# Output products of the last two chunks ordered by expert, the last chunk's as three float32r products

### What is the reference?

```python
logits = x @ gate_w.T
topk_vals, topk_idx = jax.lax.top_k(logits, TOP_K)          # 2 of 8 experts
w = jax.nn.softmax(topk_vals, axis=-1)
comb = jnp.zeros((n, E), x.dtype).at[jnp.arange(n)[:, None], topk_idx].add(w)
g = jnp.einsum('nh,ehm->enm', x, Wg)
u = jnp.einsum('nh,ehm->enm', x, Wu)
eo = jnp.einsum('enm,emh->enh', jax.nn.silu(g) * u, Wd)
y = jnp.einsum('ne,enh->nh', comb, eo)
y = y + jax.nn.silu(x @ sWg) * (x @ sWu) @ sWd
...
x = x + gb * y
```

### Which lines change?

In c6 and c7 the output products are ordered by expert block: for each block all four token tiles, so that block 0 can start before the last blocks are weighed. All tiles accumulate at once, in c6 in the two `yo` banks, in c7 in `yo[0]` (tiles 0 and 1), `yo[1]` (tile 2) and `mm[1]` (tile 3).
In c7 both factors are also split into a leading part, rounded to float32r, and its rest. ScalarE makes the leading parts, VectorE the rests, and TensorE makes three float32r products, leading times leading, leading times rest and rest times leading, instead of one float32 product. The residual of c7 is added tile by tile, and its store is in three pieces rather than two. The split tensors lie over memory that is free by then (`arg`, `mixed`, `kv`).

```diff
@@ -94,10 +94,13 @@
 
         x_in = [sb(f"x_in{h}", [P, TT, H]) for h in range(3)]
         hT = [sb(f"hT{h}", [P, KH, CH + 1]) for h in range(2)]
+        mixed_at = -(-nc.sbuf_base // 32) * 32
         mixed = sb("mixed", [P, 3, KH, CH])
+        kv_at = -(-nc.sbuf_base // 32) * 32
         kv = sb("kv", [P, 2, KH, CH])
         sgm = sb("sgm", [P, KH, CH])
         state = sb("state", [P, 3, KH, CH + 1])
+        arg_at = -(-nc.sbuf_base // 32) * 32
         arg = sb("arg", [P, 4, KH, CH])
         ev = sb("ev", [P, KH, CH])
         tmp = sb("tmp", [P, KH, CH])
@@ -121,6 +124,11 @@
         w_nat = act[:, 0:4, :].rearrange("p w (a h) -> p w a h", a=KH)
         w_up = pool_g[:, :].rearrange("p (k g n) -> p k g n", k=KH, g=2)
         sg = pool_g[:, :].rearrange("p (e n) -> p e n", e=NB)
+
+        act_h = nc.alloc_sbuf_tensor_at("act_h", [P, NB, CH], F32R, offset=arg_at)
+        act_l = nc.alloc_sbuf_tensor_at("act_l", [P, NB, CH], F32R, offset=mixed_at)
+        WdG_h = nc.alloc_sbuf_tensor_at("WdG_h", [P, NB, H], F32R, offset=kv_at)
+        WdG_l = nc.alloc_sbuf_tensor_at("WdG_l", [P, NB, H], F32R, offset=kv_at + 4 * NB * H)
 
         sel_f = tmp[0:2 * E, 0, :].rearrange("p (i n) -> p i n", i=NP)
 
@@ -152,6 +160,7 @@
             (0, 1, 2, 0, 1, 2, 3, 0, 1, 2),
             (3, 0, 1, 2, 3, 0, 1, 2, 3, 0),
         )
+        LAST_DOWN = ((yo[0], 0), (yo[0], 1), (yo[1], 0), (mm[1], 0))
         MODS = (0, 1, 3, 4, 2, 5)
         SQUARE_BANK = (mm[2], mm[3], yo[1], yo[1])
 
@@ -242,6 +251,7 @@
 
         rows_loaded = sem("rows_loaded")
         bias_done = sem("bias_done")
+        WdG_split, act_hi_done, act_lo_done = sem("WdG_split"), sem("act_hi_done"), sem("act_lo_done")
         WoG_done = sem("WoG_done")
         WdG_done = sem("WdG_done")
 
@@ -313,13 +323,13 @@
                 if n in (1, 3):
                     load_rows((n + 3) // 2)
             last = chunk(NC - 1)
-            for k in range(2):
-                sp.wait_ge(x2_done, 2 * last.n + k + 1)
-                sp.dma_start(out_chunks[last.n][:, 2 * k:2 * k + 2, :], x1[last.n % 3][:, 2 * k:2 * k + 2, :]
+            for done, t0, t1 in ((2, 0, 2), (3, 2, 3), (4, 3, 4)):
+                sp.wait_ge(x2_done, 2 * last.n + done)
+                sp.dma_start(out_chunks[last.n][:, t0:t1, :], x1[last.n % 3][:, t0:t1, :]
                              ).then_inc(stored[last.n % 3], 16)
             for h in range(3):
                 sp.wait_ge(stored[h], 16 * len([n for n in range(NC) if n % 3 == h])
-                           + (16 if last.n % 3 == h else 0))
+                           + (32 if last.n % 3 == h else 0))
 
 
         @block.gpsimd
@@ -524,6 +534,18 @@
             def comb_out(c):
                 ac.wait_ge(comb_turned, c.n + 1)
                 nc.scalar.activation(combT[0:2 * E, :], cb[0:2 * E, :], ACT.Identity).then_inc(combT_done, 1)
+
+            def down_weight_high():
+                ac.wait_ge(rw_done, NC)
+                ac.wait_ge(WdG_done, B)
+                nc.scalar.activation(WdG_h[:, :, :], WdG[:, :, :], ACT.Identity).then_inc(WdG_split, 1)
+
+            def act_high(c, e):
+                if e:
+                    ac.wait_ge(act_done, NP * c.n + e)
+                else:
+                    ac.wait_ge(prod_done, NB * c.n + 1)
+                nc.scalar.activation(act_h[:, e, :], act[:, e, :], ACT.Identity).then_inc(act_hi_done, 1)
 
             def mod_rows_out():
                 ac.wait_ge(mod_rows_mm, 1)
@@ -826,6 +848,7 @@
             silu(c6, 3)
             comb_out(c6)
             silu(c6, 4)
+            down_weight_high()
             normalise2(c7)
             affine2(c7, 0)
             affine2(c7, 1)
@@ -834,9 +857,12 @@
             silu(c7, 1)
             silu(c7, 2)
             gap_out(c7)
+            act_high(c7, 0)
             silu(c7, 3)
             comb_out(c7)
             silu(c7, 4)
+            for e in range(1, NB):
+                act_high(c7, e)
 
 
         @block.tensor
@@ -1020,16 +1046,45 @@
                     if c.half == 0:
                         pe.wait_ge(WdG_done, c.batch + 1)
 
-                if c.n == NC - 1:
-                    pe.wait_ge(x2_done, 2 * c.n - 1 + k)
-                else:
-                    pe.wait_ge(x1_done, 2 * c.n + 3 + k)
+                pe.wait_ge(x1_done, 2 * c.n + 3 + k)
                 for t in (2 * k, 2 * k + 1):
                     dst = yo[k][:, (t % 2) * H:(t % 2 + 1) * H]
                     for e in range(NB):
                         last = nc.tensor.matmul(dst, act[:, e, t * P:(t + 1) * P], WdG[:, e, :],
                                                 start=(e == 0), stop=(e == NB - 1))
                 last.then_inc(down_mm, 1)
+
+            def down_expert(c, e):
+
+                if e == 0:
+                    pe.wait_ge(prod_done, NB * c.n + 1)
+                    pe.wait_ge(x1_done, 2 * c.n + 4)
+                    pe.wait_ge(WdG_done, c.batch + 1)
+                else:
+                    pe.wait_ge(act_done, NP * c.n + e)
+                for t in range(TT):
+                    mm_t = nc.tensor.matmul(yo[t // 2][:, (t % 2) * H:(t % 2 + 1) * H],
+                                            act[:, e, t * P:(t + 1) * P], WdG[:, e, :],
+                                            start=(e == 0 and t % 2 == 0), stop=(e == NB - 1), skip_group_check=True)
+                    if e == NB - 1 and t % 2:
+                        mm_t.then_inc(down_mm, 1)
+
+            def down_last(e):
+
+                c = chunk(NC - 1)
+                if e == 0:
+                    pe.wait_ge(WdG_split, 2)
+                    pe.wait_ge(x2_done, 2 * c.n)
+                    pe.wait_ge(silu_done, NB * c.n + 4)
+                pe.wait_ge(act_lo_done, e + 1)
+                for t in range(TT):
+                    bank, at = LAST_DOWN[t]
+                    for n, (lhs, w) in enumerate(((act_h, WdG_h), (act_h, WdG_l), (act_l, WdG_h))):
+                        mm_t = nc.tensor.matmul(bank[:, at * H:(at + 1) * H], lhs[:, e, t * P:(t + 1) * P], w[:, e, :],
+                                                start=(e == 0 and n == 0 and at == 0), stop=(e == NB - 1 and n == 2),
+                                                skip_group_check=True)
+                    if e == NB - 1 and t:
+                        mm_t.then_inc(down_mm, 1)
 
             def modulation(parts):
                 for n, q in parts:
@@ -1273,10 +1328,13 @@
             up(c6, 9)
             spread_comb(c6, 3)
             spread_comb(c6, 4)
+            down_expert(c6, 0)
             turn2(c7, 0)
-            down(c6, 0)
+            down_expert(c6, 1)
             turn2(c7, 1)
-            down(c6, 1)
+            down_expert(c6, 2)
+            down_expert(c6, 3)
+            down_expert(c6, 4)
             up(c7, 0)
             logits(c7)
             up(c7, 1)
@@ -1294,8 +1352,8 @@
             up(c7, 9)
             spread_comb(c7, 3)
             spread_comb(c7, 4)
-            down(c7, 0)
-            down(c7, 1)
+            for e in range(NB):
+                down_last(e)
 
 
         @block.vector
@@ -1450,6 +1508,22 @@
                 nc.vector.tensor_tensor(
                     x1[c.n % 3][:, 2 * k:2 * k + 2, :], yo[k][:, :].rearrange("p (t h) -> p t h", t=2),
                     x1[c.n % 3][:, 2 * k:2 * k + 2, :], ALU.add).then_inc(x2_done, 1)
+
+            def down_weight_low():
+                ve.wait_ge(WdG_split, 1)
+                nc.vector.tensor_tensor(WdG_l[:, :, :], WdG[:, :, :], WdG_h[:, :, :].bitcast(F32), ALU.subtract
+                                        ).then_inc(WdG_split, 1)
+
+            def act_low(e):
+                ve.wait_ge(act_hi_done, e + 1)
+                nc.vector.tensor_tensor(act_l[:, e, :], act[:, e, :], act_h[:, e, :].bitcast(F32), ALU.subtract
+                                        ).then_inc(act_lo_done, 1)
+
+            def residual2_last(c, t):
+                ve.wait_ge(down_mm, KH * c.n + max(1, t))
+                bank, at = LAST_DOWN[t]
+                nc.vector.tensor_tensor(x1[c.n % 3][:, t, :], bank[:, at * H:(at + 1) * H],
+                                        x1[c.n % 3][:, t, :], ALU.add).then_inc(x2_done, 1)
 
             @of_chunk
             def low_part(c):
@@ -1911,6 +1985,7 @@
             gate_up(c6, 4)
             weigh(c6, 3)
             weigh(c6, 4)
+            down_weight_low()
             low_part(c7)
             residual2(c6, 0)
             residual2(c6, 1)
@@ -1919,14 +1994,19 @@
             gate_up(c7, 1)
             route(c7, 4, ROUTE_STEPS + 1)
             gate_up(c7, 2)
+            act_low(0)
             weigh(c7, 1)
             gate_up(c7, 3)
             weigh(c7, 2)
+            act_low(1)
             gate_up(c7, 4)
+            act_low(2)
             weigh(c7, 3)
             weigh(c7, 4)
-            residual2(c7, 0)
-            residual2(c7, 1)
+            act_low(3)
+            act_low(4)
+            for t in range(TT):
```

(1 more changed line is left out.)

### What did one profiled run look like?

One profiled execution on the slowest core, in us unless ns is written; L12 is line 12 of the kernel. 1 busy time (PEld: TensorE's weight loads), 2 busy tenths in 40 slices (PEclk: granted clock), 3 DMA queues, 4 the chain that ended last, 5 costly groups with the idle time before them and its releaser, 6 DMA issues.

```text
span 372.2 us, 4542 instructions
## 1 busy us (share of the span) xinstructions
PE 350.1 (94%) x1449; PEld 247.2 (66%) x1449; DVE 313.3 (84%) x617; ACT 267.9 (72%) x439; POOL 43.9 (12%) x75
## 2 busy tenths in 40 slices
PE   4895988999999999999999999999999999989986
PEld 0462534666867786776767686677776686868765
DVE  5887998999998899999899998999799889752541
ACT  3897899876985599749995999769994996241200
POOL 4300051001300230000400140011200100010000
PEclk9998899999999999999999999999999999999999
DMA  7931020000011001300030005000100001001001
GB/s 265 277 124 46 0 99 0 2 1 0 0 59 56 1 2 54 101 2 1 8 108 0 0 2 155 1 0 2 57 0 3 0 2 56 0 0 42 17 0 56
DMA packets 16240, 14.86 MB, mean 40 GB/s; under 512 B 4767, under 2 KB 15193, under 8 KB 16217
## 3 DMA queue, kind: packets, MB, share of 16 engines
q1 hardware_dynamic: 16184, 14.58, 12.9%
q10 hardware_dynamic: 32, 0.01, 0.0%
HBM read 10.38 MB, written 4.21 MB: 39 GB/s over the span
## 4 chain that ended last, share of the span: by engine, by line
PE 78%; DVE 9%; ACT 7%; issue 3%; DMA 1%; POOL 1%; SPq 0%; DVEq 0%; ACTq 0%; POOLq 0%
PE mm L999 28%; PE yo L1030 19%; PE mm L929 16%; PE yo L950 6%; PE tp L849 2%; ACT n_xn L380 2%; DVE mixed L1323 1%; DMA pool_x<-in_L_wmod_dram 1%; PE cb L1011 1%; PE cb L849 1%; DVE n_stats L1308 1%; PE cb L981 1%; PE cb L963 1%; PE cb L961 1%; DVE act L1525 1%
## 5 line engine op out<-in xcount | busy, mean ns | idle before, releaser
L929 PE MATMUL mm<-mixed,WT 128*128 128x512 f32 x192 | 90.9, 610 | 3.7 <-DVE mixed L1323 3.7
L1030 PE MATMUL yo<-WdG,act 128*128 128x256 f32 x320 | 71.8, 380 | 2.0 <-DVE act L1525 2.0
L1030 PEld LDWEIGHTS yo<-WdG,act 128*128 128x128 f32 x320 | 59.6, 190 | 10.7 <-DVE act L1525 3.2
L929 PEld LDWEIGHTS mm<-mixed,WT 128*128 128x128 f32 x192 | 36.8, 196 | 39.1 <-issue 31.6
L999 PE MATMUL mm<-h_h,w_up_h 128*128 128x512 f32 x160 | 52.7, 410 | 0.3 <-ACT sgm L505 0.3
L999 PE MATMUL mm<-h_l,w_up_h 128*128 128x512 f32 x160 | 50.4, 396 | 0.0
L999 PE MATMUL mm<-h_h,w_up_l 128*128 128x512 f32 x160 | 50.2, 395 | 0.0
L352 POOL TENSOR_TENSOR n_ve<-n_mv,small 128x4 f32<-128x4 f32 x16 | 7.4, 460 | 280.6 <-DVE n_mv L1312 280.6
L511 ACT ACTIVATE pool_g<-mm 128x512 f32<-128x512 f32 x40 | 23.4, 588 | 21.3 <-PE mm L999 21.3
L999 PEld LDWEIGHTS mm<-h_h,w_up_l 128*128 128x128 f32 x160 | 30.0, 188 | 7.4
L999 PEld LDWEIGHTS mm<-h_l,w_up_h 128*128 128x128 f32 x160 | 30.0, 188 | 7.3
(11 more groups left out here) (163 smaller groups left out, 559.3 us busy)
## 6 DMA issues: line engine op xcount, KB each, us to landing
x_in<-in_L_attn_x_dram SPq DMA_DIRECT2D x8, 512.0 KB, 5.2
out_dram<-pool_x SPq DMA_DIRECT2D x5, 512.0 KB, 3.2
gate_rows<-gate_dram SPq DMA_DIRECT2D x4, 384.0 KB, 4.7
pool_x<-in_L_wmod_dram SPq DMA_DIRECT2D x2, 512.0 KB, 6.4
out_dram<-x_third SPq DMA_DIRECT2D x2, 512.0 KB, 3.0
pool_x<-in_L_wmod_dram SPq DMA_DIRECT2D x2, 256.0 KB, 4.4
pool_g<-in_L_ffn_Wg_dram SPq DMA_DIRECT2D x2, 256.0 KB, 4.9
pool_g<-in_L_ffn_Wu_dram SPq DMA_DIRECT2D x2, 256.0 KB, 4.2
```

The source lines that it names most:

```text
L929: last = nc.tensor.matmul(mm[PROJECT_BANK[c.n][j]][:, :], WT[:, w, kc, oc * P:(oc + 1) * P], mixed[:, w, kc, :], start=(kc == 0), stop=(kc ...
L1030: last = nc.tensor.matmul(dst, act[:, e, t * P:(t + 1) * P], WdG[:, e, :], start=(e == 0), stop=(e == NB - 1))
```

### How long did it take before?

| | us |
|---|---|
| median of three runs | 373.1 (372.26 to 375.03) |
| span of the profiled execution | 372.2 |
| TensorE busy, whole span | 350.1 (94%) |
| VectorE busy | 313.3 (84%) |
| ScalarE busy | 267.9 (72%) |
| TensorE from 341.49 to 358.18 us (c7's gate and up products) | 16.69 of 16.69 busy |
| TensorE from 358.18 to 368.84 us (c7's output products) | 9.06 of 10.66 busy |

### Faster or slower?

The edit saved 1.3% of the run time.

| | before | after |
|---|---|---|
| median of six runs, us | 372.68 (371.66 to 375.03) | 368.82 (367.47 to 369.70) |
| ratio of after to before | | 0.9873, 95% interval 0.9841 to 0.9904 |
| span of the profiled execution, us | 372.2 | 366.0 |

By the ratio the kernel became faster by 1.3%, and by its interval that is 3.6 to 5.9 us. The two medians differ by 3.86 us, 1.0%. Executions in a slow state are left out of all ratios; there was one, of the kernel before, with 1785.8 us.

A forecast was written before the change was run, and what follows sets the result against it. The prediction took TensorE to bound the end. Its terms, 1.3 (c6's order) + 1.6 (c7's wait) + 1.7 (float32r products) + 0.3 (tail) = 4.9 us off, gave 368.3 us, range 366.5 to 371.5.

The forecast's parts named there:

- Waits that go: In c7, TensorE's 1.59 us of idling before the output products goes, as blocks 0 to 2 are ready: 1.6 us off.
- The ScalarE split in c6: Weight split (1.4 us) ahead of c6's normalisation leaves 0.3 to 0.5 us of idling; c7 starts about 1.3 us earlier.
- Three float32r products: In c7, 60 float32r products of 256 columns replace 20 float32 ones, 0.12 us each, 7.2 us in all: 1.7 less.
- the strongest rival: In c7, weight loads can't be hidden: 0.19 to 0.21 us per product, 12.3 us, time 373.0 us; no separate chance given.
- The rests: Six more VectorE operations, two behind the last weighing; last rest ready about when TensorE reaches block 3, not holding it.
- The tail: After the last product: half a residual addition less (0.3 us), smaller last store, less a third issue: 0.3 us off.
- The sum: Whole kernel: 1.3 + 1.6 + 1.7 + 0.3 = 4.9 us off.

### Why was the prediction right, and the steps of it that were off?

**Main cause.** c6 and c7 are the last two of the eight chunks, and the last spread of a chunk is the product that spreads its last routing shares; the output products follow it. The kernel became faster, 372.7 to 368.8 us, because TensorE, which sets the end alone, lost two waits and got shorter products. From c6's last spread to c7's first up product it took 11.42 us before and 9.70 after. With only this reordering of c6 made in the old kernel it took 9.69 us, so the order is the whole of that gain: eight output instructions, 1.73 us, fill the wait ahead of the turn of c7's tiles. From c7's last spread to its last product it took 10.88 us before and 7.46 after. With the order by block but products in float32 it took 9.01: 1.87 us are the order's, 1.55 the three float32r products'.

One thing stays open. The new order also replaces a single wait for all weighed blocks by one wait per block, and no run kept the tiles in a row with the finer waits. By an estimate from the trace of the kernel before they could do nearly the same for float32 products: the first tile's eight instructions of blocks 0 to 3, at 0.216 us, would last from 0.23 to 1.96 us after c7's last spread, and the last weighing ends 1.92 us after it (359.87 against 357.95). By the same estimate the split products would still wait: the last rest comes 3.97 us after the last spread (359.00 against 355.03), and the first tile's fifteen products last only 1.8 us, so that some 2 us of idling would stay.

**The order needs the split less than the split needs the order.** With the three float32r products by token tile, so that the first waits for the last rest, c7's stretch took 12.95 us, longer than before, and the kernel was no faster than before beyond the measurement (0.9976, 0.9945 to 1.0007). Of the 2.07 us more, 1.60 are a lower clock after the longer wait. The prediction counted the order and the split as terms that add up; that holds only for the split on top of the order.

**Waits that go: right, and a little too low.** I predicted 1.6 us for c7, read from TensorE's row "idle 1.59", and measured 1.87 with the order alone. The idle time of such a row counts from the modelled end of the product before, which is later than the moment from which the next could have been issued. From start to start, c7's first product came 1.98 us after the spread, 1.75 us more than the 0.23 us at which a following product comes. Waits are better read that way. The remaining 0.1 us is in the products themselves: forty instructions took 8.90 us by tile and 8.79 by block, and no run shows why.

**The ScalarE split in c6: the mis-sized term.** I predicted that the split of the weights puts off the normalisation by 1.25 us, so that 0.3 to 0.5 us of idling stays and c6 gains 1.3 us. It gained 1.72. The step that failed is that this delay lies on TensorE's path. Before, the normalisation ended 0.64 us ahead of the turn (331.15 against 331.79), which waited for the weighing that frees its bank; in the changed kernel the two end within 0.05 us of each other (330.48 and 330.43), and the turn comes 2.07 us after the last spread as before. Measured from c6's last spread, the normalisation ended 1.43 us after it before and 1.97 us after it now: 0.54 us later. The split took 1.26 us instead of 1.4, and the normalisation had stood 0.50 us idle for GpSimd's shift before, which the split now fills. Together with block 0's 1.73 us of products only 0.1 us of idling was left. With the split kept and the old order put back, the stretch was 11.42 us, just as without the split: it was hidden wholly. The term was not consistent in itself either: a normalisation that ends at 332.4 puts off the turn by 0.6 us, and 1.73 us of work moved ahead of it leaves a gain of 1.1 us, not 1.3.

**Three float32r products: the rate right, the term a little too high.** I estimated 0.12 us each from the 512-column products (0.235 us) and the transposes (0.11 us, each with its weight load); it was 0.118. The 1.7 us predicted for them was 1.55, as 8.9 us up to a modelled end was compared with sixty spacings of 0.12. The rate is the step on which the strongest rival turned. By that rival each product takes the 0.19 to 0.21 us that a weight load shows, sixty take 12.3 us, and the time stays near 373 (the other terms and 12.3 add up to 373.3, not to the 373.0 that I gave). The load's row says how long a load lasts, not how often one can start: in the changed kernel loads of 0.19 us start every 0.118 us, behind products that run. The Trainium skill, "TensorE: Matmul & The Clock Gate", section "LDWEIGHTS (loading the stationary operand)", gives columns / 1.2 in nanoseconds for a load, an estimated 107 ns for 128 columns. These loads start nearly that often, though each is recorded as 0.19 us long. The same page of the Trainium skill, section "Wait — 56ns, not 53.3ns?", gives N / 2.4 GHz plus about 2.5 ns for back-to-back products at the full clock, an estimated 109 ns for 256 columns; here it was 118, and the measurement decides.

**The rests: right.** They were to be ready without holding TensorE. The last was there 1.9 us before TensorE came to its block (359.00 against 360.91). The narrowest was block 3's, ready by 358.4 and used at 359.50.

**The tail: wrong.** I predicted 0.3 us less behind the last product, for a half as long addition and a smaller last store. It became 0.14 us longer, 3.51 against 3.37. That step took for granted that only the last tile's addition and store are left then. By block, all four tiles finish within the last 1.1 us. The four additions run in a row from 361.82 us on, and the last ended 0.74 us after TensorE (363.23 against 362.49); the one addition of double size ended 0.72 us after it before. The stores then come within about a microsecond of each other, and from the last addition to the end of the span it took 2.77 us instead of 2.65. The two stores of 128 KB took 2.1 us (median) from issue to landing, hardly less than the 2.2 us of 256 KB. Where the tiles finished one after the other (the products by token tile), they took 1.7 us, and the same additions and stores left a tail of 2.63 us. The smaller pieces help only if the work ahead of them is staggered.

**The sum.** Predicted 4.9 us off. The stretches show 5.0 from c6's last spread on, and the timed ratio 3.6 to 5.9. The steps that were off cancelled: 0.4 us too little in c6 and 0.4 too much in the tail, and in c7 0.3 too little for the wait and 0.15 too much for the products. That the sum came within 0.1 us is luck; the two large terms of c7, 3.3 us predicted and 3.42 measured, are not.

### What carries over to other kernels?

At the end of a kernel, where no later chunk fills a wait, order accumulating products so that the operand that comes last is used last, and wait for each operand only where it is used; then see whether a preparation (a split, a cast) still lies ahead of the first use. A split that makes products cheaper on the busiest engine pays only if the order hides its preparation: here the three products took 1.55 us off float32 products by block, and by tile, with a wait for the last rest ahead of them, c7's stretch was 2.07 us longer than with float32 products by half (12.95 against 10.88), 1.60 of it by the lower clock. When output comes in smaller pieces to shorten the tail, look at when the pieces finish, not only at their size.

### What did the runs show of the hardware?

- An idle stretch of 3.72 us ahead of the products was followed by 0.9 us of products at the full clock, then by a granted clock of 0.50 (1.2 GHz) from 360.76 to 364.16 us, and cost 1.60 us beyond the wait. In the kernel before, TensorE stood idle for 1.59 us ahead of c7's output products and for 1.67 us ahead of the turn of its tiles, and the granted clock stayed at 1.00. The Trainium skill, "TensorE: Matmul & The Clock Gate", section "HAM oscillation — how this bites in real kernels", describes waits after which TensorE's next work starts at the half clock; the trace agrees in the fall after the wait, but here the first seven products still ran at the full clock.
- At the half clock a float32r product of 256 columns took 0.213 us, one column per cycle of 1.2 GHz; at the full clock 0.118 us, not half of it (0.107).
- A float32 product is two instructions, each 0.216 us for 256 columns, together 0.43 us; three float32r products over the same columns took 0.353 us.
- In these profiles the scatter lies at the start. In the six of them, one for each kernel, c1's first scan started between 41.88 and 44.44 us, while from there to c6's last spread all took 286.03 to 286.10 us, over code that differs only in the weight split on ScalarE. So stretches between fixed points can tell apart kernels whose timed medians of a few runs overlap.
